# Scores of two heads at a time on 64 rows each of the array, read from the float16 halves in place

## The chip, the cores and the metric

The kernel runs on one core of a Trainium2 chip. The metric is the device time of one execution in microseconds (us). Three runs of the kernel before gave 4865.41, 4871.13 and 4873.25 us; the median is 4871.13 us.

## The reference

Two attention layers follow each other, each with a normalisation ahead and a residual sum behind it. Only the first layer is touched. Its input is 128 channels x 256 rows x 256 columns; it has 4 heads of 64 channels.

```python
C_Z, H_Z, W_Z, NH, C = (128, 256, 256, 4, 64)
x = (pair_rep - mu) * jax.lax.rsqrt(var + EPS) * ln_w + ln_b
q = proj(wq); k = proj(wk); v = proj(wv)        # each (B, 4 heads, 64, 256 rows, 256 columns)
g = jax.nn.sigmoid(proj(wg_w) + wg_b.reshape(1, NH, C, 1, 1))
bias = jnp.einsum('hc,bcij->bhij', wb, x)
scores = jnp.einsum('bhcij,bhcik->bhijk', q, k) * scale + bias[:, :, None, :, :]
a = jax.nn.softmax(scores, axis=-1)
o = g * jnp.einsum('bhijk,bhcik->bhcij', a, v)
o = o.transpose(0, 2, 1, 3, 4).reshape(B, C * NH, H_Z, W_Z)
return jnp.einsum('oc,bcij->boij', wrep_w, o) + wrep_b.reshape(1, C_Z, 1, 1)
```

For every one of the 256 rows i and each head, a 256 x 256 matrix of scores is made from a 64 x 256 q and a 64 x 256 k, softmax is taken along k, and the result weighs v. The second layer does the like with 8 heads of 32 channels on 128 rows of 256 tokens.

## The kernel before

The program has three stages: sums and bias products over the whole input, then the first layer row by row, then the second layer row by row. In the first layer one *step* handles one of the 256 rows. The steps are software-pipelined: the function `row0` of each engine does, for step r, the projections of row r + 1 (`nxt`), the scores and exponentials of row r (`cur`) and the tail of row r - 1 (`prv`), cut into four slots h = 0 to 3, one for each head. `each_row` (line 45) calls it in a loop of four rows. Every engine executes its instructions in the order in which they are written and waits for counters (semaphores) that the others raise; there is no scheduler.

TensorE's order in a step (lines 603 to 638) is:

- slot 0: project q and k of row r + 1 into the PSUM banks psJ (line 599), scores of head 0 (line 539), transposes of the probabilities of head 2 of row r - 1 (line 560);
- slot 1: scores of head 1, transposes of head 3 of row r - 1, the weighted values of its first two heads (line 576), transposes of its inverse sums `rwide` (line 585);
- slot 2: scores of head 2, transposes of head 0 of row r, the weighted values of the other half of row r - 1, project the gate g;
- slot 3: scores of head 3, transposes of head 1, project v (line 630), the output projection of row r - 1 (line 636).

q and k are held as two float16 numbers each, a high and a low part, in `qk_sb` (slots 0 and 1 of its third axis for q, 2 and 3 for k); a tile of 128 partitions holds two heads, 64 partitions each. ScalarE writes the high parts (lines 766 and 768), VectorE the low parts (line 944). In the kernel before, SyncE then copies them by DMA into `stacked`, with the high and the low part of one head's q above each other on 128 partitions, and the high part of k, and its low part, twice above each other (lines 316 to 326, eight DMAs a row). One matmul over 128 partitions so gives two of the four products of halves, and a head takes two matmuls for each of two 128-row tiles of the score matrix.

The scores of head h go to the PSUM bank `psS[h % 2]`. VectorE adds the bias and takes the minimum of the negated scores there (`bias_and_max`, line 911, two instructions a head), and ScalarE takes the exponentials from the same bank (`exponentials`, line 742, two a head). TensorE's scores of head g wait until the exponentials of head g - 2 are done (line 535), since they write the same bank.

VectorE's order in a step (lines 951 to 977) is: low part of q, bias of head 0, inverse sums of row r - 1 and their widening copy (lines 917 and 919), low part of k, bias of head 1, bias of head 2, gates over sums (line 927), gated outputs (line 935), bias of head 3, the copy of v (line 939), the residual sum (line 976). ScalarE's is: copies of q and k, copy of the transposed head 2 (line 748), exponentials of head 0, copy of head 3, exponentials of head 1, copy of head 0, exponentials of head 2, the gates' tanh (line 755), copy of head 1, exponentials of head 3. GpSimd normalises the input two rows at a time and sums squares.

Of the kernel before, what the change touches and what calls it, by code (L numbers as in the profile page):

```python
# [30 lines left out]
P = 128  # L31
# [39 lines left out]
def two_layers(nc, x, ln_w, ln_b, wq0, wk0, wv0, wg0, wb0, wg0_b, wrep, wrep_b,  # L71
# [3 lines left out]
    NH0 = wb0.shape[1]  # L75
# [18 lines left out]
    with ExitStack() as ctx:  # L94
# [3 lines left out]
        def sem(name):  # L98
# [61 lines left out]
        stacked1 = stacked[:]  # L160
        stacked0 = stacked1.rearrange("p b h s m w -> p b (h s) m w")[:, :, 0:3 * HH0].rearrange(
            "p b (h s) m w -> p b h s m w", s=3)
        th_sb = sb("th_sb", [P, 2, MT, W])
# [45 lines left out]

        l0_stacked = [sem(f"l0_stacked{par}") for par in range(2)]  # L210
        l1_stacked = [[sem(f"l1_stacked{par}_{hh}") for hh in range(P // D1)] for par in range(2)]
# [37 lines left out]
        def _(sp):  # L249
# [61 lines left out]
            def row0(b, k, prv, cur, nxt):  # L311
                r = b * 4 + k
                if cur and k % 2 == 0 and not (isinstance(b, int) and b * 2 + k // 2 + 2 >= NP):
                    load_pair(b * 2 + k // 2 + 2, k // 2)
                if nxt:
                    par = (k + 1) % 2
                    sp.wait_ge(S0["qe"], r + 2)
                    for hh in range(HH0):
                        for a in range(2):
                            sp.dma_start(stacked0[a * D0:(a + 1) * D0, par, hh, 0],  # L320
                                         qk_sb[hh * D0:(hh + 1) * D0, par, a]).then_inc(l0_stacked[par], 16)
                    sp.wait_ge(S0["ke"], r + 2)
                    for hh in range(HH0):
                        for a in range(2):
                            sp.dma_start(stacked0[a * D0:(a + 1) * D0, par, hh, 1:3],
                                         qk_sb[hh * D0:(hh + 1) * D0, par, 2:4]).then_inc(l0_stacked[par], 16)
                if prv and cur and k % 2 == 1 and not (isinstance(b, int) and b * 2 + k // 2 < 1):
                    store_pair(b * 2 + k // 2 - 1, (k // 2 + 1) % 2)
# [162 lines left out]
        def _(pe):  # L491
# [38 lines left out]

            def scores0(r, h, par, nth):
                g = r * NH0 + h
                if h == 0:
                    pe.wait_ge(l0_stacked[par], nth * (16 * 4 * HH0))
                wait(pe, S0["exp"], g * 2 - 2)
                m, hh = h // HH0, h % HH0
                for t in range(JT):
                    for a in range(2):
                        last = mm(psS[h % 2][:, t, :], stacked0[:, par, hh, 0, m, t * P:(t + 1) * P],  # L539
                                  stacked0[:, par, hh, 1 + a, m, :], start=(a == 0), stop=(a == 1))  # L540
                last.then_inc(S0["s"], 1)

# [46 lines left out]
            def row0(b, k, prv, cur, nxt):  # L589
# [13 lines left out]
                for h in range(NH0):  # L603
                    if nxt and h == 0:
# [5 lines left out]
                        project(1, split0["k"]).then_inc(S0["k"], 1)  # L610
                    if cur:
                        scores0(r, h, k % 2, b * 2 + k // 2 + 1)
                    if cur and h >= 2:
# [99 lines left out]
        def _(act):  # L713
# [45 lines left out]
            def row0(b, k, prv, cur, nxt):  # L759
                r = b * 4 + k  # L760
                par = (k + 1) % 2
                for h in range(NH0):
                    if nxt and h == 0:
                        wait(act, l0_stacked[par], (b * 2 + (k - 1) // 2 + 1) * (16 * 4 * HH0))
                        act.wait_ge(S0["q"], r + 2)
                        nc.scalar.activation(qk_sb[:, par, 0], psJ[0], ACT.Copy, scale=-SCALE0).then_inc(S0["qh"], 1)  # L766
                        act.wait_ge(S0["k"], r + 2)
                        nc.scalar.activation(qk_sb[:, par, 2], psJ[1], ACT.Copy).then_inc(S0["kh"], 1)
# [295 lines left out]
```

## Time and profile before

| | |
|---|---|
| median of three runs | 4871.13 us |
| profiled execution, first to last instruction | 4874.6 us |
| TensorE busy | 4590.1 us (94%) |
| VectorE busy | 3974.1 us (82%) |
| ScalarE busy | 3814.8 us (78%) |
| GpSimd busy | 2183.1 us (45%) |
| DMA | 648.94 MB, 133 GB/s on average |

The profiled execution gives the span of one execution, 4874.6 us; the trace holds no time outside it. That is 3.5 us more than the median of the timed runs. TensorE's records are pipelined: a matmul of 128 x 256 in float16 is recorded with 273 ns, but the next one starts 109 ns after it, so costs are read from starts, not from durations. The first layer runs from about 386 to 2936 us of the span; the second layer follows to the end.

### The profile page before, as it was taken

Reading aid. Unit: us, or ns where it says so; the run is one execution under the profiler, and the core shown is the slowest. Engines: PE = TensorE matmul, PEld = TensorE weight load, DVE = VectorE, ACT = ScalarE, POOL = GpSimd, SP = SyncE. Lnnn points to the kernel's source line nnn. Section 1 sums busy time; section 2 is a strip of 40 time slices with the busy share of each in tenths; the row PEclk is TensorE's granted clock in tenths of the full one; section 3 lists DMA queues with packets and bytes.
Section 4 is the critical chain, followed back from the end, with each engine's and each line's share of the span. In section 5 each row is a group of like instructions: output and inputs, shape, how many; then the busy total and the mean of one; then the engine's idle time right before and its main releaser. Section 6 shows DMA issues by size and latency. Waiting matters only on the chain.

```text
span 4874.6 us, 136268 instructions
## 1 busy us (share of the span) xinstructions
PE 4590.1 (94%) x40196; PEld 3608.2 (74%) x40196; DVE 3974.1 (82%) x12015; ACT 3814.8 (78%) x11656; POOL 2183.1 (45%) x1950
## 2 busy tenths in 40 slices
PE   4549999999999999999999998999999999999999
PEld 0007777777777777777777776888888888888887
DVE  6767888878887888878887886888888888888888
ACT  3437888888888888888888886888888888888887
POOL 3005555555555555555555543333333333333333
PEclk7769999999999999999999999999999999999999
DMA  9874444554454445554444443444434444344443
GB/s 332 323 272 126 129 131 132 133 135 131 131 132 129 130 131 132 133 135 130 132 132 129 130 118 82 106 106 105 108 104 106 106 106 108 104 106 106 106 107 92
DMA packets 492432, 648.94 MB, mean 133 GB/s; under 512 B 82672, under 2 KB 319600, under 8 KB 492400
## 3 DMA queue, kind: packets, MB, share of 16 engines
q1 hardware_dynamic: 492400, 648.55, 48.2%
q8 instruction: 16, 0.26, 0.0%
q14 instruction: 16, 0.13, 0.0%
HBM read 242.42 MB, written 70.25 MB: 64 GB/s over the span
## 4 chain that ended last, share of the span: by engine, by line
PE 85%; DVE 8%; DMA 3%; SPq 2%; issue 2%; ACT 1%; POOL 0%; DVEq 0%; POOLq 0%; ACTq 0%
PE ps L560 16%; PE ps L576 13%; PE ps L599 11%; PE ps L654 10%; PE ps L539 8%; PE ps L550 5%; PE ps L636 5%; PE ps L585 4%; DVE rwide L919 4%; PE ps L630 3%; PE ps L702 3%; PE ps L690 3%; DVE ps L911 2%; DMA p_sb<-in_ln_b_dram 1%; PE ps L507 1%
## 5 line engine op out<-in xcount | busy, mean ns | idle before, releaser
L742 ACT ACTIVATE p_sb<-ps,nmax 128x256 f32<-128x256 f32 x4096 | 1915.7, 476 | 499.2 <-DVE nmax L911 486.3
L911 DVE CUSTOM_DVE_ANT_0 ps<-ps,nbias 128x256 f32<-128x256 f32 x4096 | 1661.6, 447 | 420.2 <-PE ps L550 225.0
L560 PE MATMUL ps<-ident_sb,p_sb 128*128 128x128 f32 x8192 | 1230.0, 273 | 0.3 <-ACT p_sb L742 0.3
L748 ACT ACTIVATE pT_sb<-ps 128x512 f32<-128x512 f32 x1664 | 1004.0, 603 | 122.7 <-PE ps L560 118.4
L560 PEld LDWEIGHTS ps<-ident_sb,p_sb 128*128 128x128 f32 x8192 | 960.0, 141 | 24.6 <-ACT p_sb L742 0.9
L742 ACT ACTIVATION_READ_ACCUMULATOR p_sb<-ps,nmax 128x1 f32 x4096 | 834.6, 204 | 0.0
L576 PE MATMUL ps<-pT_sb,v_sb 128*64 128x256 f32 (+1 forms) x8192 | 829.1, 388 | 0.0
L944 DVE SCALAR_TENSOR_TENSOR qk_sb<-ps,qk_sb 128x512 f16<-128x512 f32 x768 | 528.6, 688 | 201.9 <-ACT qk_sb L766 196.0
L539 PE MATMUL ps<-stacked 128*128 128x256 f16 x4096 | 615.9, 273 | 4.1 <-DMA stacked<-qk_sb 2.8
L422 POOL TENSOR_TENSOR sqr<-x 128x512 f32<-128x512 f32 x128 | 133.0, 1039 | 1067.9 <-DVE x L976 1067.9
L911 DVE DVE_READ_ACCUMULATOR2_ANT nmax<- 128x1 f32 x4096 | 579.4, 141 | 0.0
L576 PEld LDWEIGHTS ps<-pT_sb,v_sb 128*64 128x64 f32 (+1 forms) x8192 | 355.2, 122 | 246.4 <-issue 85.6
L454 POOL TENSOR_TENSOR ya<-ya,mean_r 128x512 f32<-128x512 f32 x128 | 164.3, 1283 | 622.7 <-DMA ya<-x_dram 617.0
L539 PEld LDWEIGHTS ps<-stacked 128*128 128x128 f16 x4096 | 401.1, 98 | 46.4 <-DMA stacked<-qk_sb 3.1
L460 POOL TENSOR_TENSOR sq<-ya,bo_sb 128x512 f32<-128x512 f32 x128 | 163.5, 1277 | 553.1 <-DVE sq L1018 553.1
L550 PE MATMUL ps<-stacked 128*128 128x256 f16 x2048 | 393.8, 274 | 3.9 <-ACT p_sb L742 2.5
L755 ACT ACTIVATE th_sb<-ps,gb 128x256 f32<-128x256 f32 x768 | 325.0, 483 | 17.1 <-PE ps L654 1.0
L507 PE MATMUL ps<-ya,wb_sb 128*32 128x512 f32 x256 | 180.4, 847 | 154.7 <-DVE ya L814 153.5
L919 DVE COPY rwide<-rinv 128x512 f32<-128x512 f32 x384 | 301.9, 786 | 13.2
L585 PE MATMUL ps<-ident_sb,rwide 128*128 128x128 f32 x1536 | 240.9, 279 | 63.0 <-DVE rwide L919 63.0
L935 DVE TENSOR_TENSOR og_sb<-ps,gr_sb 128x512 f32<-128x512 f32 x384 | 265.7, 692 | 40.8 <-PE ps L576 1.0
L403 POOL TENSOR_TENSOR xln<-x_in,mean_r 128x512 f32<-128x512 f32 x128 | 162.2, 1267 | 302.1 <-DVE tall L902 292.5
(129 smaller groups left out, 8096.7 us busy)
## 6 DMA issues: line engine op xcount, KB each, us to landing
stacked<-qk_sb SPq DMA_DIRECT2D x3072, 64.0 KB, 2.0
stacked<-qk_sb SPq DMA_DIRECT2D x1024, 128.0 KB, 2.3
x_in<-in_x_dram SPq DMA_DIRECT2D x128, 256.0 KB, 3.1
w_in<-in_ln_w_dram SPq DMA_DIRECT2D x128, 256.0 KB, 3.4
b_in<-in_ln_b_dram SPq DMA_DIRECT2D x128, 256.0 KB, 3.6
x_dram<-x SPq DMA_DIRECT2D x128, 256.0 KB, 2.3
ya<-x_dram SPq DMA_DIRECT2D x128, 256.0 KB, 2.7
out_dram<-sq SPq DMA_DIRECT2D x128, 256.0 KB, 2.2
```

What stands on the lines that cost most here:

```text
L539: last = mm(psS[h % 2][:, t, :], stacked0[:, par, hh, 0, m, t * P:(t + 1) * P], stacked0[:, par, hh, 1 + a, m, :], start=(a == 0), stop=(a ...
L550: last = mm(psS[h % 2][:, t, :], stacked1[:, par, hh, 0, m, t * P:(t + 1) * P], stacked1[:, par, hh, 1, m, :], start=True, stop=True)
L560: last = nc.tensor.transpose(psT[h % 2][:, u, t * P:(t + 1) * P], p_sb[:, h % 4, t, u * P:(u + 1) * P], ident_sb[:])
L576: last = mm(psO[lo:lo + d, m, :], v_sb[:, par, u, h * d:(h + 1) * d], pT_sb[:, h, u, :], start=(u == 0), stop=(u == JT - 1), skip_group_ch ...
L585: last = nc.tensor.transpose(psJ[bank][:, m, t * P:(t + 1) * P], rwide[:, t, m * P:(m + 1) * P], ident_sb[:])
L599: last = mm(psJ[bank][:, m, :], w[:, a, m * P:(m + 1) * P], xr[c], start=(n == 0), stop=(n == 2))
L654: last = mm(psJ[bank][:, m, :], w[:, a, c, m * P:(m + 1) * P], xnT[:, e, c, :], start=(c + n == 0), stop=(c == MT - 1 and n == 2))
L742: nc.scalar.activation(p_sb[:, h % 4, t, :], psS[h % 2][:, t, :], ACT.Exp, bias=nmax[:, par, 2 * h + t:2 * h + t + 1], scale=-1.0, accum_o ...
L748: nc.scalar.activation(pT_sb[:, h], psT[h % 2], ACT.Copy).then_inc(S["pt"], 1)
L911: last = v.tensor_tensor_reduce(psS[h % 2][:, t, :], psS[h % 2][:, t, :], nbias[:, h, t, :], 1.0, BIG, ALU.add, ALU.min, nmax[:, par, 2 * ...
L919: v.tensor_copy(rwide[:].rearrange("p t (h e) -> p t h e", h=nh), rinv[:, 0:nh * JT].rearrange("p (h t) -> p t h", t=JT).unsqueeze(3) .to_ ...
L944: v.scalar_tensor_tensor(out=dst.rearrange("p m j -> p (m j)"), in0=src.rearrange("p m j -> p (m j)"), scalar=scale, in1=high.rearrange("p ...
```

## The change

The stacking DMAs, their buffers' view `stacked0` and their semaphores are gone. `scores0` is now called twice a row, in slots 0 and 2, for a pair of heads m. The operands are read from `qk_sb` in place: head hh of the pair lies on partitions 64 hh to 64 hh + 63, so each matmul uses 64 rows of the array. Three products of halves are made (`PARTS`: high x high, high x low, low x high), and the two heads' matmuls alternate, each writing its own bank `psS[hh]`. The semaphore "s" is raised by 2 by the last of the twelve matmuls of a pair. TensorE waits for the low parts of q and k themselves instead of the DMAs, and for the exponentials of all earlier heads, as both banks are written. ScalarE's copy of q into `qk_sb` waits for the scores that last read that half of the buffer, where it waited for the DMAs.

```diff
-                if nxt:
-                    par = (k + 1) % 2
-                    sp.wait_ge(S0["qe"], r + 2)
-                    for hh in range(HH0):
-                        for a in range(2):
-                            sp.dma_start(stacked0[a * D0:(a + 1) * D0, par, hh, 0],
-                                         qk_sb[hh * D0:(hh + 1) * D0, par, a]).then_inc(l0_stacked[par], 16)
-                    sp.wait_ge(S0["ke"], r + 2)
-                    for hh in range(HH0):
-                        for a in range(2):
-                            sp.dma_start(stacked0[a * D0:(a + 1) * D0, par, hh, 1:3],
-                                         qk_sb[hh * D0:(hh + 1) * D0, par, 2:4]).then_inc(l0_stacked[par], 16)
...
-            def scores0(r, h, par, nth):
-                g = r * NH0 + h
-                if h == 0:
-                    pe.wait_ge(l0_stacked[par], nth * (16 * 4 * HH0))
-                wait(pe, S0["exp"], g * 2 - 2)
-                m, hh = h // HH0, h % HH0
+            def scores0(r, m, par):
+                if m == 0:
+                    pe.wait_ge(S0["qe"], r + 1)
+                    pe.wait_ge(S0["ke"], r + 1)
+                wait(pe, S0["exp"], (r * NH0 + m * HH0) * 2)
                 for t in range(JT):
-                    for a in range(2):
-                        last = mm(psS[h % 2][:, t, :], stacked0[:, par, hh, 0, m, t * P:(t + 1) * P],
-                                  stacked0[:, par, hh, 1 + a, m, :], start=(a == 0), stop=(a == 1))
-                last.then_inc(S0["s"], 1)
+                    for n, (a, c) in enumerate(PARTS):
+                        for hh in range(HH0):
+                            rows = slice(hh * D0, (hh + 1) * D0)
+                            last = mm(psS[hh][:, t, :], qk_sb[rows, par, a, m, t * P:(t + 1) * P],
+                                      qk_sb[rows, par, 2 + c, m, :], start=(n == 0), stop=(n == 2))
+                last.then_inc(S0["s"], HH0)
...
-                    if cur:
-                        scores0(r, h, k % 2, b * 2 + k // 2 + 1)
+                    if cur and h % HH0 == 0:
+                        scores0(r, h // HH0, k % 2)
...
-                        wait(act, l0_stacked[par], (b * 2 + (k - 1) // 2 + 1) * (16 * 4 * HH0))
                         act.wait_ge(S0["q"], r + 2)
+                        wait(act, S0["s"], r * NH0)
```

TensorE's order in one step of the first layer, from the projection of k in slot 0 to the projection of g in slot 2, in the kernel before (line 599 projections, 539 scores, 560 transposes of probabilities, 576 weighted values, 585 transposes of the inverse sums; an x4 of line 576 in the program is eight instructions in the trace):

```order
L599 MATMUL ps<-xparts,k_parts 128x256 x6
L539 MATMUL ps<-stacked 128x256 x4
L560 MATMUL ps<-ident_sb,p_sb 128x128 x4
L539 MATMUL ps<-stacked 128x256 x4
L560 MATMUL ps<-ident_sb,p_sb 128x128 x4
L576 MATMUL ps<-pT_sb,v_sb 64x256 x4
L585 MATMUL ps<-ident_sb,rwide 128x128 x4
L539 MATMUL ps<-stacked 128x256 x4
L560 MATMUL ps<-ident_sb,p_sb 128x128 x4
L576 MATMUL ps<-pT_sb,v_sb 64x256 x4
L599 MATMUL ps<-xparts,g_parts 128x256 x6
```

The same stretch after the change (line 585 is now the projections, 525 the scores, 546 the transposes of probabilities, 562 the weighted values, 571 the transposes of the inverse sums):

```order
L585 MATMUL ps<-xparts,k_parts 128x256 x6
L525 MATMUL ps<-qk_sb 128x256 x12
L546 MATMUL ps<-ident_sb,p_sb 128x128 x8
L562 MATMUL ps<-pT_sb,v_sb 64x256 x4
L571 MATMUL ps<-ident_sb,rwide 128x128 x4
L525 MATMUL ps<-qk_sb 128x256 x12
L546 MATMUL ps<-ident_sb,p_sb 128x128 x4
L562 MATMUL ps<-pT_sb,v_sb 64x256 x4
L585 MATMUL ps<-xparts,g_parts 128x256 x6
```

The scores of head 1 moved from slot 1 up to slot 0, those of head 3 from slot 3 up to slot 2, and each pair takes 12 matmuls where two heads took 8.

ScalarE around the start of a step in the kernel before, with the semaphores that each instruction waits for (line 755 gates, 748 copies of transposed probabilities, 742 exponentials, 766 and 768 the copies of q and k):

```order
L755 ACTIVATE th_sb<-ps,gb 128x256 [waits l0_gr,l0_g]
L755 ACTIVATE th_sb<-ps,gb 128x256
L748 ACTIVATE pT_sb<-ps 128x512 [waits l0_t]
L742 ACTIVATE p_sb,rsum<-ps,nmax 128x256 [waits l0_max]
L742 ACTIVATE p_sb,rsum<-ps,nmax 128x256
L766 ACTIVATE qk_sb<-ps 128x512 [waits l0_q,l0_stacked0]
L768 ACTIVATE qk_sb<-ps 128x512 [waits l0_k]
```

And after it (lines 741, 734, 728, 752 and 754 in the same roles):

```order
L741 ACTIVATE th_sb<-ps,gb 128x256 [waits l0_gr,l0_g]
L741 ACTIVATE th_sb<-ps,gb 128x256
L734 ACTIVATE pT_sb<-ps 128x512 [waits l0_t]
L728 ACTIVATE p_sb,rsum<-ps,nmax 128x256 [waits l0_max]
L728 ACTIVATE p_sb,rsum<-ps,nmax 128x256
L752 ACTIVATE qk_sb<-ps 128x512 [waits l0_s,l0_q]
L754 ACTIVATE qk_sb<-ps 128x512 [waits l0_k]
```

No instruction moved here; one wait of the copy of q changed from the DMAs to the scores. VectorE's and GpSimd's orders are the same in both kernels.

## Rows read from the trace of the kernel before

**Rows 1.** The page, busy time by engine and the chain that ended last.

```profile
PE 4590.1 (94%) x40196; PEld 3608.2 (74%) x40196; DVE 3974.1 (82%) x12015; ACT 3814.8 (78%) x11656; POOL 2183.1 (45%) x1950
...
PE 85%; DVE 8%; DMA 3%; SPq 2%; issue 2%; ACT 1%; POOL 0%; DVEq 0%; POOLq 0%; ACTq 0%
```

**Rows 2.** Busy time by stretch: us, engines' busy time, granted clock, DMA share, GB/s.

```profile
1000.00:1600.00 600.00, 585.22 (x4818) 462.14 (x4817) 481.11 (x1446) 484.95 (x1448) 335.51 (x300) 1.00 0.50 132
```

**Rows 3.** Groups by line, TensorE, 1000 to 1600 us: busy, mean ns, idle before.

```profile
L539 PE MATMUL ps<-stacked 128*128 128x256 f16 x964 | 144.6, 273 | 0.0
...
L585 PE MATMUL ps<-ident_sb,rwide 128*128 128x128 f32 x240 | 38.5, 283 | 14.8 <-DVE rwide L919 14.8
```

**Rows 4.** Timeline of TensorE, one step: start us, us to the last one's end, instructions.

```profile
1203.31 1.03 PE L636 MATMUL ps<-og_sb,wrep_sb 128*128 128x256 f32 x4
1204.18 0.82 PE L599 MATMUL ps<-xparts,q_parts 128*128 128x256 f16 x6
1204.84 0.82 PE L599 MATMUL ps<-xparts,k_parts 128*128 128x256 f16 x6
1205.49 0.60 PE L539 MATMUL ps<-stacked 128*128 128x256 f16 x4
...
1208.91 0.63 PE L585 MATMUL ps<-ident_sb,rwide 128*128 128x128 f32 x4 [0.49 <-DVE rwide L919]
1209.37 0.60 PE L539 MATMUL ps<-stacked 128*128 128x256 f16 x4
1209.81 0.60 PE L560 MATMUL ps<-ident_sb,p_sb 128*128 128x128 f32 x4
1210.34 1.08 PE L576 MATMUL ps<-pT_sb,v_sb 128*64 128x256 f32 x8
1211.35 0.83 PE L599 MATMUL ps<-xparts,g_parts 128*128 128x256 f16 x6
```

**Rows 5.** Timeline of VectorE and ScalarE in the same step.

```profile
1206.29 0.43 DVE L911 CUSTOM_DVE_ANT_0 ps<-ps,nbias 128x256 f32<-128x256 f32 x1
...
1207.25 1.51 DVE L919 COPY rwide<-rinv 128x512 f32<-128x512 f32 x1
...
1210.17 0.47 ACT L742 ACTIVATE p_sb<-ps,nmax 128x256 f32<-128x256 f32 x1 [1.47 <-DVE nmax L911]
...
1210.99 0.20 ACT L742 ACTIVATION_READ_ACCUMULATOR p_sb<-ps,nmax 128x1 f32 x1
```

**Rows 6.** Timeline of the next step, the same instructions.

```profile
1214.41 0.82 PE L599 MATMUL ps<-xparts,q_parts 128*128 128x256 f16 x6
...
1216.52 0.43 DVE L911 CUSTOM_DVE_ANT_0 ps<-ps,nbias 128x256 f32<-128x256 f32 x1
...
1217.48 0.43 DVE L919 COPY rwide<-rinv 128x512 f32<-128x512 f32 x1
...
1220.15 0.20 ACT L742 ACTIVATION_READ_ACCUMULATOR p_sb<-ps,nmax 128x1 f32 x1
```

**Rows 7.** Timeline of VectorE and ScalarE, the later slots of a step.

```profile
1200.66 0.68 DVE L927 SCALAR_TENSOR_TENSOR gr_sb<-th_sb,ps 128x512 f32<-128x512 f32 x1
...
1201.99 0.84 ACT L755 ACTIVATE th_sb<-ps,gb 128x256 f32<-128x256 f32 x2
...
1202.86 0.60 ACT L748 ACTIVATE pT_sb<-ps 128x512 f32<-128x512 f32 x1
```

**Rows 8.** Timeline of TensorE, second layer, around an idle time, and undisturbed.

```profile
2986.94 1.42 PE L702 MATMUL ps<-wo_parts,og_parts 128*128 128x256 f16 x6 [2.06 <-POOL og_parts L468]
...
2991.02 0.38 PE L550 MATMUL ps<-stacked 128*128 128x256 f16 x2
...
4208.73 0.82 PE L702 MATMUL ps<-wo_parts,og_parts 128*128 128x256 f16 x6
...
4211.13 0.38 PE L550 MATMUL ps<-stacked 128*128 128x256 f16 x2
```

**Rows 9.** Busy time by stretch, the 3.3 us behind that idle time.

```profile
2987.10:2990.40 3.30, 3.30 (x17) 2.62 (x16) 1.42 (x5) 0.52 (x3) 0.00 (x0) 0.50 0.42 102
```

**Rows 10.** DMA issues: instructions, KB each, median us to landing.

```profile
stacked<-qk_sb SPq DMA_DIRECT2D x1024, 128.0 KB, 2.3
```

More of the change, by code:

```diff
@@ L160, in two_layers @@
         stacked1 = stacked[:]
-        stacked0 = stacked1.rearrange("p b h s m w -> p b (h s) m w")[:, :, 0:3 * HH0].rearrange(
-            "p b (h s) m w -> p b h s m w", s=3)
         th_sb = sb("th_sb", [P, 2, MT, W])
@@ L208, in two_layers @@
         S0, S1 = layer_sems(0), layer_sems(1)
-        l0_stacked = [sem(f"l0_stacked{par}") for par in range(2)]
         l1_stacked = [[sem(f"l1_stacked{par}_{hh}") for hh in range(P // D1)] for par in range(2)]
```

## The prediction

> **What bounds the kernel now.** I read the page first: TensorE is busy for 94% of the span and holds 85% of the chain that ended last [rows 1]. The windows say that it is so inside the first layer: 585 of 600 us busy, at a granted clock of 1.00 [rows 2]. The groups by line then give the length of a step. There are 16 score matmuls a row, and 964 of them in 600 us are 60.25 rows, so 9.96 us a row [rows 3]; 256 rows make 2550 us. TensorE's only named idle time there is 14.8 us before line 585, 0.25 us a row [rows 3]. So before the change TensorE is nearly always at work and everybody else is in time for it. The last view is the timeline, to get durations between starts, and to see by how much the others are in time.
>
> **What the score matmuls cost.** From the start of a score group to the next group is 0.44 us for four matmuls, 0.109 us each (1209.37 to 1209.81 [rows 4]); four heads are 1.74 us a row. Now 24 matmuls run on half of the rows each. If two halves run beside each other, they take 12 places of 0.109 us, 1.31 us; if not, 24 places, 2.62 us. No row shows a matmul on 64 rows. The nearest is line 576, which uses 64 of the columns: eight of them, with all that surrounds them, take 1.10 us (1209.81 + 0.44 to 1211.35), while the same number of 256-column float32 matmuls on the whole array, line 636, cost 0.87 us for four, 0.217 each, which would be 1.74 for eight [rows 4]. So column halves do run beside each other (four places, 0.87 us), and going into the split and out of it costs 1.10 - 0.87 = 0.23 us, 0.09 of it ahead of the first matmul (1210.25 to 1210.34). I take row halves to do the same, since that is the nearest row. A pair of heads then costs 6 x 0.109 + 0.23 = 0.88 us, and two heads cost 0.87 before: nothing is won on TensorE, +0.02 us a row. Both ends are kept: 0.65 us without a switch, 12 x 0.109 + 0.23 = 1.54 us without the overlap.
>
> The Trainium skill (TensorEngine Tiling (Array Packing), Overview, Theoretical Speedup) promises up to a factor of two when the contracted dimension is at most 64. The Trainium skill (TensorEngine Tiling (Array Packing), Tiling Modes, Key Properties) also says that a change of tiling mode drains the array; the 0.23 us around line 576 agrees with that.
>
> **The wait that is added.** The pair writes both score banks, so the scores of heads 2 and 3 wait for the exponentials of head 1, where before the scores of head 2 waited for head 0 only. Head 1's exponentials stand behind a long row of VectorE's work. Counted from the start of a step (project q at 1204.18 [rows 4]):
> - q and k end at 1.31 (1205.49 - 1204.18). The pair's first matmul starts at 1.40, its last at 1.40 + 0.04 + 5 x 0.109 = 1.98, and it is over 0.273 us later at 2.25. Before, bias of head 0 started 0.20 us after the score group's recorded end (1205.49 + 0.60 to 1206.29 [rows 4, 5]), so it now starts at 2.45; it was 2.11.
> - From that start to the end of head 1's exponentials VectorE and ScalarE do bias 0, inverse sums, the widening copy, low part of k, bias 1, exponentials 1. The order is unchanged, and nobody in between waits for TensorE. In one step this takes 1210.99 + 0.20 - 1206.29 = 4.90 us [rows 5], in the next 1220.15 + 0.20 - 1216.52 = 3.83 us [rows 6]. They differ by the widening copy, 1.51 us in one and 0.43 us in the other; I let them go on alternating.
> - A wait for VectorE costs TensorE some 0.15 us (1207.25 + 1.51 to 1208.91 [rows 4, 5]). So the second pair starts at 7.50 or 6.43.
>
> What TensorE has to do until then is short: the pair (to 2.19), eight transposes 0.87, values 1.10, to 4.16; the transposes of the inverse sums start then, or at 5.07 where the slow copy holds them up, and end at 4.62 or 5.53. So TensorE stands idle for some 1.8 us in one step and 0.9 + 2.0 us, with 0.46 us of work between, in the other.
>
> Queued behind the waiting scores is the whole second half of the step: the pair itself and its exit (0.65 + 0.14 = 0.79), transposes 0.44, values 1.10, g 0.65, transposes 0.44, v 0.65, the output projection 0.87 (1203.31 to 1204.18 [rows 4]), together 4.94 us. The step ends at 12.44 or 11.37, mean 11.91, against 9.96: **+1.95 us a row, 256 rows, +499 us**.
>
> Nobody in that half is later still. In the quick step bias 2 starts at 7.50, and two biases of 0.87 with gates and outputs at 0.68 and about as much [rows 7] end at some 10.6; the outputs, ahead of bias 3, are there at 9.7 and the output projection comes at 10.50. ScalarE's tanh (0.84) follows g, and head 3's exponentials behind it and a copy of 0.60 [rows 7] end at about 12.1; the next step's first pair, which waits for them, comes at 11.37 + 1.31 = 12.68. That is 0.6 us to spare.
>
> **The clock.** All that is at a granted clock of 1.00, since TensorE was never idle for long in this layer. In the second layer there is one gap of 2.06 us; right behind it the clock is 0.50, 1.2 GHz [rows 8, 9]. The work from that gap on took 2991.02 - 2986.94 = 4.08 us; the same groups at full clock, 2.40 us (4208.73 to 4211.13 [rows 8]). One fall costs 1.7 us. The slow step's idle time is larger than 2.06 us, in two pieces; the quick one's 1.8 us is smaller. I take one fall in each slow step: 128 x 1.7 = **+218 us**. The ends are none, and one in every row, +435 us.
>
> **What is removed.** Eight DMAs a row go, of which the larger, 1024 in all, landed after 2.3 us [rows 10]. They ran beside a whole step of TensorE's work: the low part of k comes right behind the widening copy, which ends 1208.76 - 1204.18 = 4.58 us into a slow step [rows 4, 5], and the stacked copy is used at the next step's 1.31. Nothing waits for them in steady state, so I cost them at nothing; the new wait for the low parts is satisfied several us ahead. SyncE's loads and stores only move earlier in its queue. ScalarE's new wait is for scores issued 5 us earlier in the step before: nothing.
>
> **The sum.** 4874.6 + 499 + 218 = 5592 us by the profiled execution; the median is 3.5 us below its span, so **5590 us**.
>
> **The rivals.**
> - The stall as above, and the clock stays up, since neither piece of idle time is longer than 2.0 us: 4871 + 499 = 5370 us.
> - The halves do not run beside each other. Each pair is 0.65 us longer, both lie in the chain, 1.31 us a row, +335 us: 5705 us, or 5925 us with the falls. Against it stands line 576; for it, that no row has two 128-column weight loads at once.
> - The other side, faster: the stall does not come and a pair costs 6 x 0.109 = 0.65 us, because row halves need no switch. Then 4 x 0.109 = 0.44 us a row, 112 us, is gained: 4760 us. It decides from the point where head 1's exponentials end by 4.6 us into the step, 1.8 us earlier than I have them; only a VectorE relieved of its slow copy and more would do it, and even the quick step, where the copy takes 0.43 us, misses that. The factor of two of the Trainium skill (the page and section above) is this case.
> - Nothing changes: the pair's waits are hidden as the single heads' were. It needs the same 1.8 us.
>
> **How the numbers follow.** The forecast with falls has a chance of 0.50, with its own range of 5480 to 5720; the stall at full clock 0.20; halves one after the other 0.18; the faster case 0.04; nothing 0.02; something slower still, such as a clock that stays low for longer, 0.06. The range from 5340 to 5900 us holds the first two, the ends of the fall count (5370 to 5806), and half of the third. A difference within 0.2% (10 us) can't be told from none for this kernel. Faster by more than that 0.04, within 0.02, slower 0.94.
>
> **What would show it.** TensorE idle before the second pair of a step, released by ScalarE's exponentials, 1.8 to 2.0 us a row. Pairs of score matmuls some ns apart, pairs 0.109 us apart; 0.109 us between single matmuls would mean the third case. The first layer's steps 11.4 and 12.4 us apart, plus 1.7 us where the granted clock reads 0.50. The second layer unchanged. The prediction is wrong if that idle time is under 1 us a row, if the widening copy stops alternating (128 x 1.1 us either way), or if the clock shows several low stretches a row.

## The result, and the profile after

The changed kernel takes 5373.22 us (median of four runs, 5368.47 to 5377.73) against 4872.19 us for the kernel before beside it: 1.1031 times the time, with a 95% interval of 1.1015 to 1.1046. It is 10% slower. The time lies inside the range given, 217 us below the likeliest case and outside that case's own range (5480 to 5720 us). It is on the number of the first rival (5370 us); but its parts are neither's, as the traces show.

The page of the kernel after, busy time by engine and the chain that ended last, is to be held against [rows 1]:

```profile
PE 4693.6 (87%) x42244; PEld 3482.0 (65%) x42244; DVE 3922.7 (73%) x12015; ACT 3783.0 (70%) x11656; POOL 2177.7 (41%) x1950
...
PE 72%; DVE 11%; issue 6%; ACT 6%; DMA 3%; SPq 2%; POOL 0%; DVEq 0%; POOLq 0%; ACTq 0%
```

TensorE has gone from 94% to 87% of the span. VectorE and ScalarE, which held 9% of the chain together, now hold 17%: TensorE waits for them. The stretches of the kernel after, with the columns of [rows 2]; the second is a short one with a low clock:

```profile
1000.00:1600.00 600.00, 509.67 (x4425) 361.43 (x4423) 392.64 (x1209) 398.45 (x1207) 278.91 (x250) 0.97 0.13 44
1177.20:1180.40 3.20, 2.98 (x20) 1.80 (x22) 1.33 (x5) 0.60 (x3) 3.04 (x3) 0.50 0.61 222
```

In the same 600 us TensorE is busy for 510 us instead of 585, and the granted clock, 1.00 before, is 0.97: at places it is 0.50, which is 1.2 GHz. The DMA share fell from 0.50 to 0.13. The groups by line for TensorE in this stretch say where the 90 us of idle time stand (before: [rows 3]):

```profile
L525 PE MATMUL ps<-qk_sb 64*128 64x256 f16 x1200 | 88.1, 283 | 79.2 <-ACT p_sb L728 79.2
...
L571 PE MATMUL ps<-ident_sb,rwide 128*128 128x128 f32 x200 | 32.1, 283 | 11.1 <-DVE rwide L905 11.1
```

79.2 us lie ahead of the score pairs, released by ScalarE's exponentials; 24 matmuls a row, so 1200 are 50 rows in 600 us where there were 60.25. Two steps on TensorE's timeline (before: [rows 4]; line 585 the projections, 525 the scores, 546 transposes, 571 the inverse sums; the brackets hold the idle time ahead; the last line has 10 of the pair's 12 matmuls, as the view ends there):

```profile
1207.14 0.82 PE L585 MATMUL ps<-xparts,q_parts 128*128 128x256 f16 x6
...
1208.55 0.83 PE L525 MATMUL ps<-qk_sb 64*128 64x256 f16 x12
1209.31 1.09 PE L546 MATMUL ps<-ident_sb,p_sb 128*128 128x128 f32 x8
...
1213.45 0.83 PE L525 MATMUL ps<-qk_sb 64*128 64x256 f16 x12 [1.46 <-ACT p_sb L728]
...
1218.44 0.82 PE L585 MATMUL ps<-xparts,q_parts 128*128 128x256 f16 x6
...
1223.15 0.63 PE L571 MATMUL ps<-ident_sb,rwide 128*128 128x128 f32 x4 [0.44 <-DVE rwide L905]
1225.50 0.72 PE L525 MATMUL ps<-qk_sb 64*128 64x256 f16 x10 [1.72 <-ACT p_sb L728]
```

The first of the two is a quick step, 11.30 us from q to q, with one idle time of 1.46 us; the second is a slow one, with 0.44 and 1.72 us. VectorE, ScalarE and GpSimd in the same two steps (before: [rows 5, 6]; line 897 the bias, 905 the widening copy, 728 the end of an exponential, 410 a sum on GpSimd):

```profile
1209.58 0.43 DVE L897 CUSTOM_DVE_ANT_0 ps<-ps,nbias 128x256 f32<-128x256 f32 x1 [0.18 <-PE ps L525]
...
1210.54 0.43 DVE L905 COPY rwide<-rinv 128x512 f32<-128x512 f32 x1
...
1213.20 0.20 ACT L728 ACTIVATION_READ_ACCUMULATOR p_sb<-ps,nmax 128x1 f32 x1
...
1220.88 0.43 DVE L897 CUSTOM_DVE_ANT_0 ps<-ps,nbias 128x256 f32<-128x256 f32 x1 [0.18 <-PE ps L525]
...
1221.46 1.27 POOL L410 TENSOR_TENSOR sum<-sum,sqr 128x512 f32<-128x512 f32 x1
...
1221.84 1.17 DVE L905 COPY rwide<-rinv 128x512 f32<-128x512 f32 x1
...
1225.24 0.20 ACT L728 ACTIVATION_READ_ACCUMULATOR p_sb<-ps,nmax 128x1 f32 x1
```

**The account of the first layer.** A step's length is read from the starts of its first score group. From the first row's to the last row's are 255 steps: 379.0 to 2918.4 us before, 9.958 us each; 374.4 to 3417.1 us after, 11.932 us each. That is 1.974 x 256 = 505 us, all of the loss. Sorted by length the steps after are of three kinds: some 11.30 us (126 of them), 12.04 us (81), and 13.6 us (45). Slow steps come every second time; the 45 are slow steps in which the clock falls, and are 1.55 us longer. Without falls the mean is (11.30 + 12.04) / 2 = 11.67, so the wait is worth 1.71 x 256 = 438 us and the falls 45 x 1.55 = 70 us.

### The profile page after: what moved, and what is told of

Its sections match the earlier page's. It is cut to its first block, busy times and chain, and to the rows that moved or that the text cites. A ratio compares the mean times of both kernels' runs of the same rounds, so it can differ in the third digit from the quotient of the medians.

```text
span 5375.9 us, 137759 instructions
## 1 busy us (share of the span) xinstructions
PE 4693.6 (87%) x42244; PEld 3482.0 (65%) x42244; DVE 3922.7 (73%) x12015; ACT 3783.0 (70%) x11656; POOL 2177.7 (41%) x1950
## 4 chain that ended last, share of the span: by engine, by line
PE 72%; DVE 11%; issue 6%; ACT 6%; DMA 3%; SPq 2%; POOL 0%; DVEq 0%; POOLq 0%; ACTq 0%
PE ps L546 13%; PE ps L562 10%; PE ps L585 10%; PE ps L640 9%; PE ps L525 8%; DVE ps L897 6%; ACT p_sb L728 5%; PE ps L536 5%; PE ps L622 4%; PE ps L688 3%; PE ps L616 3%; PE ps L676 3%; DVE qk_sb L930 2%; DVE nmax L897 2%; DMA abuf<-in_ln_b_dram 1%
## 5 line engine op out<-in xcount | busy, mean ns | idle before, releaser
L546 PEld LDWEIGHTS ps<-ident_sb,p_sb 128*128 128x128 f32 x8192 | 940.2, 142 | 133.1 <-issue 117.3
L562 PE MATMUL ps<-pT_sb,v_sb 128*64 128x256 f32 (+1 forms) x8192 | 850.7, 394 | 0.0
L728 ACT ACTIVATION_READ_ACCUMULATOR p_sb<-ps,nmax 128x1 f32 x4096 | 846.5, 207 | 0.0
L525 PE MATMUL ps<-qk_sb 64*128 64x256 f16 x6144 | 451.2, 283 | 407.3 <-ACT p_sb L728 407.3
L525 PEld LDWEIGHTS ps<-qk_sb 64*128 64x128 f16 x6144 | 267.6, 97 | 553.6 <-ACT p_sb L728 467.2
L536 PE MATMUL ps<-stacked 128*128 128x256 f16 x2048 | 394.2, 274 | 3.9 <-ACT p_sb L728 2.9
L925 DVE COPY v_sb<-ps 128x512 f32<-128x512 f32 x384 | 264.9, 690 | 82.5 <-PE ps L616 82.5
```

Source lines behind the costliest of these rows:

```text
L525: last = mm(psS[hh][:, t, :], qk_sb[rows, par, a, m, t * P:(t + 1) * P], qk_sb[rows, par, 2 + c, m, :], start=(n == 0), stop=(n == 2))
L536: last = mm(psS[h % 2][:, t, :], stacked1[:, par, hh, 0, m, t * P:(t + 1) * P], stacked1[:, par, hh, 1, m, :], start=True, stop=True)
L546: last = nc.tensor.transpose(psT[h % 2][:, u, t * P:(t + 1) * P], p_sb[:, h % 4, t, u * P:(u + 1) * P], ident_sb[:])
L562: last = mm(psO[lo:lo + d, m, :], v_sb[:, par, u, h * d:(h + 1) * d], pT_sb[:, h, u, :], start=(u == 0), stop=(u == JT - 1), skip_group_ch ...
L728: nc.scalar.activation(p_sb[:, h % 4, t, :], psS[h % 2][:, t, :], ACT.Exp, bias=nmax[:, par, 2 * h + t:2 * h + t + 1], scale=-1.0, accum_o ...
```

## The experiments

The theory: the pair fills both score banks, so its second call waits for all of head 1's chain on VectorE and ScalarE, and everything behind it on TensorE waits too; the idle time then lets the clock fall. The rivals: the row halves are themselves dear (a switch of the array, or halves that do not overlap), or the loss has to do with the operands and their DMAs. The first runs tell these apart; the later ones ask whether the order of the work, or the row halves, can be worth something.

### Pairs with the stacked operands

The kernel before, with its stacking DMAs and its 128-row matmuls; only the two heads of a pair are put together, with the pair's wait.

```diff
-                wait(pe, S0["exp"], g * 2 - 2)
+                if h % HH0 == 0:
+                    wait(pe, S0["exp"], g * 2)
...
-                    if cur:
-                        scores0(r, h, k % 2, b * 2 + k // 2 + 1)
+                    if cur and h % HH0 == 0:
+                        for hh in range(HH0):
+                            scores0(r, h + hh, k % 2, b * 2 + k // 2 + 1)
```

> The kernel before, with its DMAs and its whole-array matmuls on the stacked halves, but the scores of two heads issued together and the wait for all earlier exponentials ahead of each pair. If the added wait makes the loss: two heads are 0.87 us of matmuls and no mode switch, so the steps are those of the changed kernel less some 0.2 us in the chain, about 11.7 us a step, and the time is 5280 to 5390 us. If the halves on 64 rows and their mode switches make the loss: no change, 4860 to 4890 us.

Measured: 5377.82 us (two runs), 1.1033 times the kernel before (1.1011 to 1.1055), with steps of 11.935 us on average. TensorE's group of the scores, 1000 to 1600 us:

```profile
L540 PE MATMUL ps<-stacked 128*128 128x256 f16 x800 | 115.2, 292 | 72.1 <-ACT p_sb L744 72.1
```

The same stretch as a whole:

```profile
1000.00:1600.00 600.00, 515.78 (x4018) 394.02 (x4016) 396.46 (x1206) 399.87 (x1206) 279.09 (x250) 0.96 0.41 109
```

The same time with the DMAs still there (share 0.41) and without one matmul on 64 rows in this layer. So the pair and its wait make a loss of this size without row halves, and the removed DMAs don't show in it. The total is the same, but not its parts. The quick steps take 11.04 us instead of 11.30, as the bias of head 0 follows head 0's own scores and starts 2.11 us into the step (1206.97 to 1209.08) instead of 2.44; slow steps without a fall of the clock take 12.11 us. The mean of these two is 11.58 us against 11.67, 24 us less in the layer, and 64 falls instead of 45 give it back.

### Halves written one after the other

```diff
-                    for n, (a, c) in enumerate(PARTS):
-                        for hh in range(HH0):
+                    for hh in range(HH0):
+                        for n, (a, c) in enumerate(PARTS):
```

> The changed kernel, with the six matmuls of one head ahead of the six of the other, instead of in turn. If two row halves overlap only when their matmuls alternate, a pair takes twelve places of 0.109 us instead of six: 0.65 us more, twice in the chain of a step, 1.31 us a row and 335 us in all: 5710 us, more with falls of the clock. If the engine overlaps them whatever the order, or hides them in the idle time, 5373 us as the changed kernel.

For each 128-row tile the edit puts three matmuls of one head ahead of three of the other, not six ahead of six as the expectation has it. Measured: 5377.76 us (two runs), 1.1033 times (1.1011 to 1.1055), the same as after. The pair on TensorE's timeline:

```profile
1210.30 0.84 PE L525 MATMUL ps<-qk_sb 64*128 64x256 f16 x12
1211.07 1.09 PE L546 MATMUL ps<-ident_sb,p_sb 128*128 128x128 f32 x8
```

From the pair to the transposes is 0.77 us, as with alternating halves (1208.55 to 1209.31). So the three matmuls of the second head ran beside the three of the first although they are written behind them. This run so doesn't give the price of halves that don't overlap; the run on unequal halves below goes on from here.

### The two biases of a pair together

VectorE's bias of head 1 moves up, right behind that of head 0, ahead of the inverse sums, the widening copy and the low part of k.

```diff
-                    if cur:
+                    if cur and h != 1:
                         bias_and_max(S0, r, h, NH0, k % 2, nbias0)
+                    if cur and h == 0:
+                        bias_and_max(S0, r, 1, NH0, k % 2, nbias0)
```

> The changed kernel, with VectorE's bias of head 1 right behind that of head 0, ahead of the inverse sums, their widening copy and the low part of k. Theory: head 1's exponentials end earlier by the time of those three (0.2 + 0.43 or 1.17 + 0.65 us), limited by ScalarE, which still has head 0's exponentials and one copy ahead; the second pair starts 0.8 to 1.2 us earlier, and the time is 5070 to 5200 us. If the wait were for something else than that chain on VectorE and ScalarE, or the gain were given back by the later inverse sums: 5350 to 5380 us.

Measured: 5089.63 us (two runs), 1.0442 times (1.0421 to 1.0463), 284 us less than after. TensorE's groups:

```profile
L525 PE MATMUL ps<-qk_sb 64*128 64x256 f16 x1332 | 91.9, 271 | 24.9 <-ACT p_sb L728 24.9
...
L571 PE MATMUL ps<-ident_sb,rwide 128*128 128x128 f32 x224 | 35.2, 280 | 26.1 <-DVE rwide L905 26.1
```

And the stretch of 600 us:

```profile
1000.00:1600.00 600.00, 549.06 (x4887) 391.71 (x4885) 412.18 (x1334) 434.42 (x1336) 308.19 (x278) 1.00 0.14 48
```

The wait ahead of the pairs fell from 79.2 us (1.58 a row) to 24.9 us (0.45 a row, 55.5 rows), the clock stays at 1.00, and all steps are 10.80 us. The order on VectorE, an engine busy for only 73% of the span, was more than half of the loss. Part of what is left is a longer wait elsewhere: the transposes of the inverse sums now wait 26.1 us (0.47 a row) for the widening copy, which comes later.

### Work for TensorE in the idle time

Eight matmuls of 0.109 us each are written into a bank that the next transposes overwrite; nothing reads them.

```diff
                         turn_sums(S0, r - 1, 2)
+                        if cur and nxt:
+                            copied(pe, S0, r - 1, 2, NH0)
+                            for n in range(8):
+                                mm(psT[0][:, 0, :], xr[0][:, 0:P], xr[0], start=True, stop=True)
```

> The changed kernel, with eight extra matmuls of 0.109 us each on TensorE behind the transposes of the inverse sums, in the idle time ahead of the second pair (1.5 to 1.7 us long); their result is overwritten and not used. Theory: TensorE's idle time is what lets the clock fall, some 48 times in the first layer at 1.6 us each; with the gap half filled the granted clock stays at 1.00 there and the time falls by about 75 us, to 5300 us, though the engine does more work. Rival: the clock falls anyway, or its falls are hidden, and the time is 5373 us; or the extra matmuls delay the pair, and it is more.

Measured: 5310.61 us (four runs), 1.0899 times (1.088 to 1.0917): 63 us less than after, by work that is of no use. The stretch:

```profile
1000.00:1600.00 600.00, 552.71 (x4944) 402.25 (x4943) 400.97 (x1233) 408.36 (x1237) 283.45 (x255) 1.00 0.13 44
```

The clock is 1.00, no step is of the third kind, and the other two keep their lengths (11.3 and 12.0, mean 11.663). With part of the idle time filled the falls are gone; they cost 63 to 70 us in all. The wait itself is left, 438 us.

### GpSimd's sums later

The widening copy takes 1.17 us in slow steps and 0.43 us in quick ones. In the slow one it overlaps a GpSimd sum. Here GpSimd's sums wait until the copy of that step is done.

```diff
                 wait(pool, S0["fin"], p * 2 + 2)
+                if not (isinstance(p, int) and p == NP - 1):
+                    wait(pool, S0["wide"], p * 2 + 3)
                 wait(pool, S0["sstep"], p * 3)
```

> The changed kernel, with GpSimd's sums of each pair of rows held back until VectorE's next widening copy is done. Theory: that copy is slow in every second step because it overlaps one of GpSimd's sums, and ends with it; held back, the copy takes 0.43 us in every step, the slow step of 12.04 us becomes one of 11.30, 95 us less, and with the shorter idle time of TensorE most falls of the clock go too, up to 75 us: 5200 to 5290 us. Rival: the copy's length has another cause, or its time is hidden: 5373 us; or GpSimd comes late and holds up the input: more.

Measured: 5377.64 us (two runs), 1.1035 times (1.1013 to 1.1057), the same as after, so the expected gain did not come. VectorE and GpSimd in two steps of this kernel:

```profile
1211.12 1.16 POOL L400 TENSOR_TENSOR xparts<-xln,xparts 128x512 f16<-128x512 f32 x1
...
1211.47 1.09 DVE L907 COPY rwide<-rinv 128x512 f32<-128x512 f32 x1
...
1224.86 0.43 DVE L907 COPY rwide<-rinv 128x512 f32<-128x512 f32 x1
```

The sums are out of the way, but another GpSimd operation, of the normalisation, now overlaps the copy of every other step. The copy ends 0.28 us after that operation (1211.12 + 1.16 = 1212.28; 1211.47 + 1.09 = 1212.56), as in the kernel after (1222.73 and 1223.01). In the whole first layer of the kernel after, 127 copies overlap a GpSimd operation that began before them, and each ends 0.28 us behind it; the 126 that overlap none take 0.43 us. This shows whose end the copy waits for; what the step gains without any overlap wasn't tried on this kernel.

### A new order for the kernel after

If waiting in order is the loss, an order that puts other work between a pair and the next should bring it back. TensorE's step becomes (waits left out):

```diff
+                    project(0, split0["q"]).then_inc(S0["q"], 1)
+                    turn_probs(S0, r - 1, 2, NH0)
+                    project(1, split0["k"]).then_inc(S0["k"], 1)
+                    scores0(r, 0, k % 2)
+                    turn_probs(S0, r - 1, 3, NH0)
+                    weigh_values(S0, r - 1, 0, NH0, D0, (k - 1) % 2)
+                    turn_sums(S0, r - 1, 2)
+                    weigh_values(S0, r - 1, 1, NH0, D0, (k - 1) % 2)
+                    project(0, split0["g"]).then_inc(S0["g"], 1)
+                    scores0(r, 1, k % 2)
...
+                    turn_probs(S0, r, 0, NH0)
...
+                    turn_probs(S0, r, 1, NH0)
```

Between the second pair and the transposes of head 0 stands v, between these and head 1's the output projection. VectorE does the inverse sums first, then the biases of heads 0 and 1, both low parts, gates and outputs, the biases of heads 2 and 3, the copy of v and the residual sum. ScalarE's order follows.

> The changed kernel with its work in another order, all of it kept. TensorE does the weighted values of both halves, the inverse sums and the gate projection between the two pairs of a step; VectorE does the inverse sums first, the two biases of a pair together, and the low parts, gates and outputs behind them; ScalarE does the exponentials of a pair together. Theory: the wait for both score banks is a matter of order; with 2.2 us more of TensorE's work in the gap and head 1's exponentials some 1.5 us earlier, no idle time is left and a step costs its matmuls, about 9.6 us: 4770 to 4850 us. Rival: the second gap, ahead of the next row's first pair, opens instead, as heads 2 and 3 now come last: 4950 us or more.

Measured: 4814.14 us (four runs), 0.9879 times the kernel before (0.9863 to 0.9896). The stretch:

```profile
1000.00:1600.00 600.00, 600.00 (x5426) 432.64 (x5425) 475.50 (x1479) 470.96 (x1484) 347.91 (x310) 1.00 0.16 54
```

TensorE has no idle time at all in this stretch, and a step is 9.73 us. The same pairs, the same wait, and it costs nothing: what the wait costs is decided by what stands around it.

### The same order for the kernel before, and its low parts earlier

The same order with single heads on stacked operands, scores of heads 0 and 1 where the first pair stands (head 3's transposes between them) and of heads 2 and 3 after g and after head 0's transposes; this tells whether the row halves earn anything.

```diff
+                    scores0(r, 0, k % 2, b * 2 + k // 2 + 1)
...
+                    scores0(r, 1, k % 2, b * 2 + k // 2 + 1)
...
+                    scores0(r, 2, k % 2, b * 2 + k // 2 + 1)
...
+                    scores0(r, 3, k % 2, b * 2 + k // 2 + 1)
```

> The kernel before (stacked halves, DMAs, a wait for the head before last) in the same order as the reordered changed kernel, the scores of heads 0 to 3 in four places. If the order alone takes away the idle time that the kernel before had ahead of the transposes of the inverse sums (0.25 us a row, 64 us), it is 4790 to 4830 us, as fast as the reordered changed kernel, and the row halves are worth nothing on TensorE. If the pair form is worth something by itself, it stays 30 us or more above that one.

Measured: 4874.39 us (ten runs), 0.9998 times (0.9989 to 1.0008): no change, where 4790 to 4830 us were expected of the order alone. TensorE's timeline and the stacking DMAs that it waits for:

```profile
1214.32 0.82 PE L599 MATMUL ps<-xparts,k_parts 128*128 128x256 f16 x6
1215.29 0.61 PE L539 MATMUL ps<-stacked 128*128 128x256 f16 x4 [0.15 <-DMA stacked<-qk_sb]
```

The scores start 0.97 us behind k (1214.32 to 1215.29), where they started 0.65 us behind it in the kernel before (1204.84 to 1205.49 [rows 4]). In this order the low parts come behind both biases, so the DMAs start late and land after the scores are due. That is a fault of the order, and not yet a merit of the row halves. The next kernel puts the low parts right behind the bias of head 0.

```diff
                     bias_and_max(S0, r, 0, NH0, k % 2, nbias0)
-                    bias_and_max(S0, r, 1, NH0, k % 2, nbias0)
                 if nxt:
                     low_part(qk_sb[:, par, 1], qk_sb[:, par, 0], psJ[0], -SCALE0, S0["qh"], S0["qe"], r + 2)
                     low_part(qk_sb[:, par, 3], qk_sb[:, par, 2], psJ[1], 1.0, S0["kh"], S0["ke"], r + 2)
+                if cur:
+                    bias_and_max(S0, r, 1, NH0, k % 2, nbias0)
```

> The reordered kernel before, with the low parts of q and k right behind the bias of head 0, so that the stacking DMAs, which end just when the next row's first scores want them (0.2 to 0.3 us of idle time a step), go out 0.9 us earlier. If the DMAs are what the reordered kernel before waits for, and the row halves are worth nothing else: 4800 to 4820 us, as the reordered changed kernel. If something else holds it: 4860 to 4880 us.

Measured: 4804.29 us (four runs), 0.9866 times (0.985 to 0.9882). The group of its scores:

```profile
L539 PE MATMUL ps<-stacked 128*128 128x256 f16 x988 | 148.2, 273 | 0.0
```

And the stretch of 600 us:

```profile
1000.00:1600.00 600.00, 600.00 (x4950) 474.82 (x4949) 479.21 (x1486) 485.23 (x1486) 348.44 (x310) 1.00 0.51 135
```

With the DMAs in time TensorE is busy throughout here too, and the interval overlaps that of the new order with row halves. The gain over the kernel before is the order's; the row halves add nothing to it that these runs can tell.

### Unequal halves

All six matmuls of head 0 are written ahead of head 1's, and head 1's are cut into twelve of 128 columns, so that the records of the two halves can be told apart by their shape.

```diff
+                for hh in range(HH0):
+                    wide = W // (1 + hh)
...
+                        for lo in range(0, W, wide):
+                            for n, (a, c) in enumerate(PARTS):
+                                last = mm(psS[hh][:, t, lo:lo + wide], qk_sb[rows, par, a, m, t * P:(t + 1) * P],
+                                          qk_sb[rows, par, 2 + c, m, lo:lo + wide], start=(n == 0), stop=(n == 2))
```

> The changed kernel with all matmuls of the pair's first head written ahead of those of its second, and the second head's cut into 128 columns each, twice as many, so that the records show which half a matmul belongs to. If the engine starts the second half's matmuls while the first half's still wait for their turn, 256-column and 128-column records lie beside each other from the first on, and the time is 5370 to 5400 us. If matmuls start in the order written and halves only overlap at the seam, six of 256 columns stand ahead of twelve of 128, 0.65 us longer a pair, and the time is 5700 us.

Measured: 5811.45 us (a single run), 438 us over the kernel after and slower than either expectation. The score instructions of one pair, by line, counted from 1210.00 us on in two stretches that end 10 ns apart (1210.252 and 1210.262; the columns are the count, the shortest, median and longest duration in ns, the first and last start, and the shapes):

```profile
L527 PE MATMUL ps<-qk_sb x3: 269/269/280, 1210.0 to 1210.2; 64*128 64x256 f16 x3
...
L527 PE MATMUL ps<-qk_sb x4: 226/269/280, 1210.0 to 1210.3; 64*128 64x256 f16 x3, 64*128 64x128 f16 x1
```

The pair on TensorE's timeline:

```profile
1210.02 1.08 PE L527 MATMUL ps<-qk_sb 64*128 64x256 f16 x18 [1.71 <-ACT p_sb L730]
1211.03 0.66 PE L548 MATMUL ps<-ident_sb,p_sb 128*128 128x128 f32 x4
```

The stretch of 600 us:

```profile
1000.00:1600.00 600.00, 525.86 (x4396) 377.64 (x4395) 337.79 (x1056) 348.66 (x1055) 245.77 (x220) 0.87 0.11 38
```

Head 1's first matmul, seventh as written, begins right behind head 0's third, while the fourth to sixth have not begun; so it is in all 512 pairs of the layer. So TensorE does take a matmul on the other rows ahead of earlier ones, but not from any distance: with five or four of the first half not yet begun it waited, with three it began; in the run on halves written one after the other there were never more than two, and it began at once. The group takes 1.01 us (1210.02 to 1211.03), 0.25 us more than 0.76, and two of them a row are 128 of the 438 us. The rest fits the clock, 0.87 here: 253 falls instead of 45, at some 1.5 us each as in the kernel after, are 312 us. Its quick steps have falls too, though their one idle time is 1.45 us, as in the kernel after (1.46), where none of them had any. Why the clock falls in nearly every step, with idle times no longer than there, this run doesn't show.

### Shorter copies in the new order, and the weighted values together

The new order of the kernel after with GpSimd's sums later:

```diff
+                if not (isinstance(p, int) and p == NP - 1):
+                    wait(pool, S0["wide"], p * 2 + 3)
```

> The reordered changed kernel with GpSimd's sums held back until the next widening copy is done, so that this copy takes 0.43 us in more of the steps. Theory: with TensorE at work all the time (600 of 600 us busy), a shorter copy on VectorE has nothing to give: 4805 to 4820 us, as without. If VectorE still sets the step: 20 to 60 us less.

Measured: 4810.24 us (two runs), 0.9874 times (0.9855 to 0.9894), as without it. VectorE's group of the widening copy, here:

```profile
L920 DVE COPY rwide<-rinv 128x512 f32<-128x512 f32 x62 | 32.1, 518 | 2.1
```

In the new order alone its mean is 896 ns:

```profile
L918 DVE COPY rwide<-rinv 128x512 f32<-128x512 f32 x62 | 55.6, 896 | 2.1
```

The copy is 0.38 us shorter and nothing comes of it, since TensorE was no longer waiting. What is left is TensorE's own work, so the last run takes one switch of the array out of it: both halves of the weighted values, on 64 columns, stand together.

```diff
-                    wait(pe, S0["fin"], r - 1)
-                    turn_sums(S0, r - 1, 2)
                     weigh_values(S0, r - 1, 1, NH0, D0, (k - 1) % 2)
+                    wait(pe, S0["fin"], r - 1)
+                    turn_sums(S0, r - 1, 2)
```

> The reordered changed kernel, with the two halves of the weighted values one right behind the other, ahead of the transposes of the inverse sums, so that TensorE goes into the column split and out of it once a row instead of twice. By the 0.23 us read around one such group: 0.2 to 0.25 us a row less, 50 to 60 us in all: 4750 to 4765 us. If the switch is hidden or the second half waits for its copies: 4810 us.

Measured: 4744.55 us (four runs), 0.974 times the kernel before (0.9724 to 0.9756), the best of all, and some 5 us below what was expected. A step of it on TensorE:

```profile
1201.25 0.82 PE L585 MATMUL ps<-xparts,q_parts 128*128 128x256 f16 x6
...
1204.44 1.95 PE L562 MATMUL ps<-pT_sb,v_sb 128*64 128x256 f32 x16
1206.32 0.66 PE L571 MATMUL ps<-ident_sb,rwide 128*128 128x128 f32 x4
...
1210.72 0.82 PE L585 MATMUL ps<-xparts,q_parts 128*128 128x256 f16 x6
```

The step is 9.47 us, 0.26 less than 9.73; the price that the prediction put on going into a split and out of it was 0.23 us. The same edit on the stacked operands wasn't run, so it stays open whether the best kernel needs the row halves.

## Why the prediction was right and wrong

**The mechanism held.** The bias of head 0 starts 2.44 us into the step (1207.14 to 1209.58), where 2.45 was worked out. The 0.20 us in it, from the end of the scores to the bias, was read where VectorE had only just ended the low part of q (1205.66 + 0.69 = 1206.35, the bias at 1206.29), so it could have had another cause; where the bias does wait for TensorE, it is 0.20 as well (1208.55 + 0.83 to 1209.58). The pair with its exit and entry takes 0.76 + 0.10 = 0.86 us, predicted 0.88: the halves run beside each other, two every 0.109 us. From that bias to the end of head 1's exponentials the quick step takes 1213.20 + 0.20 - 1209.58 = 3.82 us, predicted 3.83. The work queued behind the second pair takes 4.99 us (1213.45 to 1218.44), predicted 4.94. The quick step, 11.30 us, was forecast as 11.37. That nothing waited for the removed DMAs agrees with the run with pairs on stacked operands, which has them and takes the same time, and with the kernel before in the new order and with its low parts earlier, where TensorE is busy throughout beside them.

**The slow step's copy was too long in the sum.** The term was 4.90 us from bias 0 to the exponentials; it measures 1225.24 + 0.20 - 1220.88 = 4.56. The prediction let the widening copy keep its 1.51 us. It is 1.17 us now, because the copy doesn't cost a fixed time: it ends some 0.28 us after the GpSimd operation that it overlaps, and it now starts nearer to that end. The wait of TensorE for ScalarE was put at 0.15 us, the price of a wait for VectorE, and is 0.05 (1213.40 to 1213.45). The slow step is 12.04 us instead of 12.44, the mean 11.67 instead of 11.91: 438 us instead of 499.

**The clock's term failed.** One fall in each of 128 slow steps was counted, 218 us; there were 45 falls of 1.55 us, 70 us. The price of a fall was nearly right (1.7), the count was not. It rested on a single gap of 2.06 us [rows 8] and on idle times of 0.9 + 2.0 us; the real ones are 0.44 + 1.72 us, a consequence of the shorter copy and wait. That the falls need the idle time is shown by the run that filled part of it. That the shorter idle time is why there were fewer is not shown: the pairs on stacked operands had 64 falls with 0.48 + 1.72 us, and the unequal halves one in nearly every step with 0.21 + 1.71 and 1.45 us. Which steps are struck stays open. So the time came out at the rival "the clock stays up" by luck: a smaller wait and a few falls, 438 + 70 us, add up to its larger wait alone, 499 us.

**Nothing else moved.** The faster case needed head 1's exponentials 1.8 us earlier; the run with the biases together gave some of that, and it was still slower than before. The second layer is unchanged: from its first output projection to its last it takes 1884 us before and 1885 us after.

## What to carry to other kernels

When one call fills both buffers of a pair of buffers, the other engines' whole chain on them lands on the path of the engine that fills them: add up that chain from starts in the trace, and then what stands queued behind the waiting instruction. Before giving the change up, look at the order: moving a consumer's work for the same buffers together, and putting independent work behind the pair, turned 10% slower into 1.2% faster here, and grouping the matmuls that split the array into 2.6%. Test a new order on the old kernel too, or its gain is put down to the wrong part.

## What the chip showed that was not expected

- Matmuls on the two row halves ran beside each other although three of one half were written ahead of three of the other, and with six ahead the seventh overtook the fourth. The Trainium skill (TensorE: Matmul & The Clock Gate, Part 3: Packing small matmuls, The mechanism) says that matmuls start and end in the order of the program, with no reordering. By the length of the pair in the first of these runs and the records of the second their starts don't, across different rows; the measurement decides. So the sentence above that every engine executes its instructions in the order in which they are written doesn't hold for these starts.
- VectorE's copy of 128 x 512 float32 values, 0.43 us alone, took 1.09, 1.17 and 1.51 us in the steps shown, beside a GpSimd operation that had begun before it, and ended 0.28 to 0.29 us after it. The Trainium skill (SBUF — State Buffer, Who interferes with whom) says that a copy can contend with a GpSimd operation for a shared pair of ports, and that the one that starts first holds them for its whole instruction while the other waits; the trace agrees.
- Eight matmuls of no use, 0.87 us of work in every row, made the kernel after 63 us faster; the granted clock then stayed at 1.00 (1000 to 1600 us).
